# Spectral stage of a small transformer tower: mix of 64 instead of 128 columns per frequency

## The chip, the cores and the metric

The kernel is one program on one core of one Trainium2 chip. The time is device microseconds of that core, from one launch. Engines: PE (TensorE) multiplies matrices into PSUM, DVE (VectorE) and ACT (ScalarE) work on tiles and copy PSUM out to SBUF, POOL (GpSimd) does some element work, SP (SyncE) issues DMAs. PE runs at one of two granted clocks, 1.2 and 2.4 GHz; the profile shows the share granted (0.5 or 1.0).

## The reference, cut to what matters

The program computes a vision tower: token selection, attention, a mixture of experts, a spectral layer, a tree of linear nodes. Only the spectral layer (`_stu_forward`) is changed. It works on 4 sequences of 2049 tokens (a class token and 2048) with 64 channels, as the cut-down reference shows:

```
v_f = jnp.fft.rfft(eig_vecs, n=n, axis=0)                 # 24 filters of 512 taps
u_f = jnp.fft.rfft(inputs, n=n, axis=1)
conv = jnp.fft.irfft(v_f[None, :, :, None] * u_f[:, :, None, :], n=n, axis=1)[:, :l]
x_tilde = (conv * (eig_vals ** 0.25)[None, None, :, None]).reshape(b, l, k * d)
delta_phi = x_tilde @ m_phi                               # (24 * 64) x 64
deltas = delta_phi + ar_u                                 # ar_u: three shifted products with m_u
...   # then a recurrence over t with two 64 x 64 matrices m_y
```

The kernel takes the filters into the frequency domain, multiplies there by one complex 64x64 matrix per frequency (the mix of the 24 filters with m_phi), and goes back, in windows of 512 tokens with 1024-point transforms.

## The kernel before, in words

The program is a row of stages; each stage (`stage_stu` is the spectral one) is a block in which every engine runs its own list of instructions, with semaphores between them. The order of each engine's list is the order written in its section.

Frequencies are 512, in four groups `ft` of 128, and eight halves `h` of 64 (`h // 2` is the `ft`). Tokens are 4 sequences `b`, each of 4 windows and a tail, so 20 columns `c` (`NC`). Real and imaginary parts lie on partitions 0 to 63 and 64 to 127 of a tile: a contraction over 128 partitions sums a channel's real and imaginary products.

- Start. POOL zeroes nine tiles in order (L1977 to L1985), each with a count on the semaphore `init`; XF and V4 are the last two. SP waits for all nine (L1932) before it loads the input U (in the space of A's second part), small weights, the forward table F (2 MB) and m_phi. PE turns the tokens (L2009), makes the three shifted products (L2015), and the filters' spectrum (L2022). DVE scales that into V4, four versions (L2219 on). SP loads the inverse table G (2 MB) after that (L1947).
- `forward(ft, b)` (L2034): 32 matmuls, each issued as two PE instructions, into one of two PSUM banks `pS`. ACT copies the result to Xs (`keep`, L2166), DVE adds neighbouring windows into XF (`fold`, L2238 to L2244) and frees the bank.
- `mix(h, q)` (L2050): 64 matmuls of 24x64 weights and 64 columns, on 4 row and 2 column groups of PE, into the four banks `pA`. ACT and DVE copy one half each to A (`mix_out`, L2176 and L2254), 128x1024. A has two parts, by the parity of `h`. A holds, per frequency, 128 output columns: 64 for the real and 64 for the imaginary result.
- `products(h, q)` (L2066): 16 matmuls, for 16 frequencies, with 20 token columns as weights and 128 columns of A moving, on 4 column groups, into a bank `pP` (two in turn). ACT copies it to Yf (`product_out`, L2185).
- After four quarters SP stores Yf to DRAM by frequency (L1951, four DMAs, in pieces of 512 B), waits, and loads it back with the frequencies on partitions (YT, L1958, 64 rows of 10 KB). Before the load it waits until PE no longer reads the YT of the `ft` before.
- `inverse(ft, n)` (L2080): one window (8 instructions of 512 columns) from YT and G into a bank `pS`, for both halves of an `ft` together; DVE adds it into ACC (`add`, L2271). `n` = 8 are the tails.

PE's list (L2083 to L2098) is: four forwards of `ft` 0, the four quarters of mix 0, and then for each half and quarter

```
if h + 1 < NH:
    mix(h + 1, q)
products(h, q)
if h % 2 == 1 and h // 2 + 1 < NFT:
    forward(h // 2 + 1, q)
for ft, n in back.get((h, q), []):
    inverse(ft, n)
```

`back` puts the inverse windows of `ft` into quarters 2 and 3 of half 2 ft + 2 and 0 to 2 of half 2 ft + 3; those of the last `ft` come at the end. ACT's and DVE's lists follow the same order. A DVE or PE instruction that waits holds back all that stands behind it on that engine; so do SP's waits hold back its DMAs. After the last inverse come the recurrence's steps (L2100 on) and the next stages, which the change does not touch.

## Time and profile before

| | before |
|---|---|
| time, three runs | 3992.28 us median (3991.89 to 3999.98) |
| span of the profiled execution | 3983.6 us |
| spectral stage in it, from the first memset to the last sum | 3016.5 to 3447.7 us |
| PE busy | 3170.2 us, 80% |
| DVE, ACT busy | 2693.7 us, 68%; 2270.3 us, 57% |
| mean granted clock of PE | 0.903 |

The profile is of one execution; its own time is known as the span, from the first instruction to the last, and the time of a run has some microseconds around it. Busy time of PE counts matmuls that overlap as one. Start times in the rows are microseconds from the start of the span, "x" is a count of instructions, and what stands in brackets is the idle time of the engine ahead of the row and what ended it.

### The profile page before, as it was taken

How to read it: one execution, taken by the hardware profiler on the slowest of the kernel's cores; microseconds unless marked ns; L12 is line 12 of the kernel's file. 1: busy time of each engine (PE TensorE's matmuls, PEld its weight loads, DVE VectorE, ACT ScalarE, POOL GpSimd, SP SyncE). 2: the span in 40 equal slices, each digit the busy share in tenths (PEclk: the TensorE clock that was granted, in tenths of full speed). 3: DMA queues.
4: the chain of work that ended last, by engine and by line, in shares of the span. 5: the costliest groups of instructions: out<-in, count | busy, mean ns of one | idle time of the engine just before them, and what ended most of it. 6: DMA issues, size and time to landing. Idle time of an engine off the chain costs nothing. (4 is left out here: it accounts for less than half of the span.)

```text
span 3983.6 us, 59548 instructions
## 1 busy us (share of the span) xinstructions
PE 3170.2 (80%) x21786; PEld 1537.6 (39%) x21787; DVE 2693.7 (68%) x4547; ACT 2270.3 (57%) x4791; POOL 685.6 (17%) x680
## 2 busy tenths in 40 slices
PE   4549999999999999847888878659996898663485
PEld 4323333333333333224444434223223775552353
DVE  3629999999999999838787878324442343375496
ACT  2139999999899999834555555613332321121243
POOL 0311111111111111120000000024421000203654
PEclk9979999999999999968998989869997798866798
DMA  2041112111111111030000000153324113261112
GB/s 48 6 117 22 22 22 52 32 22 31 32 22 22 36 40 22 1 99 6 9 12 7 13 4 10 47 105 74 69 63 111 30 36 69 52 158 44 33 34 59
DMA packets 114668, 168.34 MB, mean 42 GB/s; under 512 B 67635, under 2 KB 92596, under 8 KB 106444
## 3 DMA queue, kind: packets, MB, share of 16 engines
q1 hardware_dynamic: 99764, 153.24, 17.1%
q0 software_dynamic: 5248, 5.71, 0.5%
q10 hardware_dynamic: 9393, 5.88, 0.5%
q8 instruction: 166, 2.72, 0.3%
q14 instruction: 97, 0.79, 0.1%
HBM read 86.55 MB, written 40.19 MB: 32 GB/s over the span
## 5 line engine op out<-in xcount | busy, mean ns | idle before, releaser
L1038 DVE TENSOR_REDUCE att_NM<-att_ring 121x1 f32<-121x1024 f32 x1088 | 1253.6, 1213 | 85.3 <-PE att_ring L878 84.5
L958 ACT ACTIVATE att_ring<-att_ring,att_NM 121x1024 f32<-121x1024 f32 x1088 | 1184.3, 1089 | 68.2 <-DVE att_NM L1038 64.4
L876 PE MATMUL att_ring<-att_q,att_k 64*121 64x512 f32 x2176 | 1142.3, 628 | 67.0 <-ACT att_ring L958 41.0
L878 PE MATMUL att_ring<-att_q,att_k 64*121 64x512 f32 x2176 | 1142.2, 628 | 0.0
L876 PEld LDWEIGHTS att_ring<-att_q,att_k 64*121 64x121 f32 x2176 | 330.3, 180 | 770.5 <-ACT att_ring L958 607.7
L1412 ACT ACTIVATE gqa_PT<-gqa_ring 121x484 f32<-121x484 f32 (+3 forms) x912 | 359.2, 450 | 197.8 <-PE gqa_ring L1339 131.3
L1456 DVE TENSOR_REDUCE gqa_NM<-gqa_ring 121x1 f32<-121x484 f32 (+1 forms) x720 | 374.8, 578 | 117.7 <-PE gqa_ring L1316 77.6
L878 PEld LDWEIGHTS att_ring<-att_q,att_k 64*121 64x121 f32 x2176 | 330.3, 180 | 0.0
L1339 PE MATMUL gqa_ring<-gqa_QS,gqa_KS 128*121 128x484 bf16 (+3 forms) x912 | 270.0, 326 | 35.9 <-ACT gqa_PT L1412 23.1
L1316 PE MATMUL gqa_ring<-gqa_KS,gqa_QS 128*121 128x484 bf16 (+1 forms) x720 | 252.5, 375 | 41.2 <-ACT gqa_PT L1412 19.1
L1796 DVE TENSOR_TENSOR moe_hh<-moe_sg,moe_p 128x484 f32<-128x484 f32 x204 | 134.1, 657 | 201.4 <-ACT moe_sg L1733 201.4
L1733 ACT ACTIVATE moe_sg<-moe_p 128x484 f32<-128x484 f32 x204 | 117.0, 573 | 219.8 <-PE moe_p L1690 219.8
L1690 PE MATMUL moe_p<-moe_fs,moe_W 64*64 64x484 f32 (+1 forms) x544 | 219.3, 611 | 19.0 <-POOL moe_xw L1643 19.0
L1691 PE MATMUL moe_p<-moe_xw,moe_W 64*64 64x484 f32 (+1 forms) x544 | 219.2, 610 | 0.0
L958 ACT ACTIVATION_READ_ACCUMULATOR att_ring<-att_ring,att_NM 121x1 f32 x1088 | 211.4, 194 | 0.0
L1353 PE MATMUL gqa_pA<-gqa_PT,gqa_V 121*32 121x484 f32 (+3 forms) x1824 | 183.0, 475 | 5.7 <-DVE gqa_YT L1490 4.9
L1339 PEld LDWEIGHTS gqa_ring<-gqa_QS,gqa_KS 128*121 128x121 bf16 x912 | 121.1, 142 | 160.5 <-ACT gqa_PT L1412 69.0
L735 POOL TENSOR_TENSOR att_pr<-att_q,att_k 128x2049 f32<-128x2049 f32 x16 | 72.2, 4510 | 606.8 <-PE att_ring L852 576.6
L744 POOL TENSOR_TENSOR att_WV<-att_VW,att_at 121x2176 f32<-121x2176 f32 x16 | 61.3, 3833 | 634.6 <-DVE att_at L1016 574.2
L2611 ACT ACTIVATE tree_pq<-tree_pL,tree_xt 128x64 f32<-128x64 f32 x384 | 88.9, 314 | 109.1 <-DVE tree_both L2723 107.3
L1316 PEld LDWEIGHTS gqa_ring<-gqa_KS,gqa_QS 128*121 128x121 bf16 x720 | 103.0, 146 | 120.6 <-ACT gqa_PT L1412 37.7
L1275 POOL COPY gqa_TK<-gqa_PB 121x128 bf16<-121x128 bf16 (+1 forms) x120 | 27.4, 277 | 692.8 <-DVE gqa_PB L1451 692.8
(459 smaller groups left out, 4778.7 us busy)
## 6 DMA issues: line engine op xcount, KB each, us to landing
moe_xw<-route_weights SPq DMA_DIRECT2D x17, 968.0 KB, 7.3
att_k<-att_k SPq DMA_DIRECT2D x32, 512.2 KB, 6.9
att_q<-att_q SPq DMA_DIRECT2D x32, 512.2 KB, 8.3
n_T<-h SPq DMA_DIRECT2D x40, 192.0 KB, 4.2
by_freq<-stu_Yf SPq DMA_DIRECT2D x32, 160.0 KB
stu_YT<-by_freq SPq DMA_DIRECT2D x8, 640.0 KB, 5.5
moe_fs<-x_moe SPq DMA_DIRECT2D x4, 1028.5 KB, 10.5
sel_X<-in_x SPq DMA_DIRECT2D x4, 1024.0 KB
```

The source lines that it names most:

```text
L876: nc.tensor.matmul(to[0:TT, 0:512], lo[0:64, par, TT * t:TT * t + TT], mlo[0:64, par, CK * ck:CK * ck + 512], start=True, stop=True)
L878: nc.tensor.matmul(to[0:TT, 512:1024], hi[64:128, par, TT * t:TT * t + TT], mhi[64:128, par, CK * ck + 512:CK * ck + 1024], start=True, st ...
L958: nc.scalar.activation(to[0:TT, :], to[0:TT, :], ACT.Exp, bias=NM[0:TT, turn % 2, g, ck:ck + 1], accum_out=SS[0:TT, turn % 2, g, ck:ck + 1 ...
L1038: nc.vector.tensor_reduce(NM[0:TT, turn % 2, g, ck:ck + 1], slot("score", turn, n)[0:TT, :], AX.X, ALU.max, negate=True).then_inc(S["max_r ...
L1316: ins = nc.tensor.matmul(to[0:T, 0:T * k], QS[:, par, h, T * t:T * t + T], KS[:, par, h // 2, GW * kg:GW * kg + T * k], start=True, stop=n ...
L1339: ins = nc.tensor.matmul(to[0:T, 0:T * k], KS[:, par, h // 2, T * s:T * s + T], QS[:, par, h, T * t0:T * (t0 + k)], start=True, stop=(s != ...
L1353: nc.tensor.matmul(pA[32 * i:32 * i + 32, o:o + T * k], V1[:, par, s, i // 2, :], PT[:, H * (n % QUADS) + i, 0:T * k], start=(s == 0), sto ...
L1412: nc.scalar.activation(PT[:, i % (QUADS * H), 0:T * k], bank("scores", n, h)[0:T, 0:T * k], ACT.Exp).then_inc(S["exped"], 1)
L1456: nc.vector.tensor_reduce(NM[:, u % 2, h, t % 4, kg:kg + 1], bank("maximum", n, 0)[0:T, 0:T * k], AX.X, ALU.max, negate=True).then_inc(S[" ...
L1690: nc.tensor.matmul(p1[cols, n % 3, 0:MC], W13[lo, g, cols], fs[lo, MC * i:MC * i + MC], start=True, stop=True).then_inc(S["up1"], 1)
L1691: nc.tensor.matmul(p3[cols, n % 3, 0:MC], W13[hi, g, cols], xw[hi, i % 3, :, e, :], start=True, stop=True).then_inc(S["up3"], 1)
L1796: nc.vector.tensor_tensor(hh[:, n % 4, :], sg[:, n % 3, :], p3[:, n % 3, 0:MC], ALU.mult).then_inc(S["hid_ready"], 1)
```

## The change

Per frequency, A now holds 64 columns in place of 128, because only one product with the mixed filters is kept for each of real and imaginary contraction rows; instead the token spectra are kept in two orders in XF (`v` = 0: as they are; `v` = 1: real and imaginary parts exchanged, one of them negated), so that 40 token columns are the weights of the products and give real and imaginary results. Mix runs per `ft` in four quarters of 32 matmuls with 128 columns. V is two versions (V2). `fold` gains two DVE operations that write the second order across partitions, behind a wait on DVE itself; for frequency 0 and 512 (in `ft` 0) three small ones more. Forwards of the next `ft` stand in the even half, mixes from its last quarter on in the odd one (`mix_at`). Tables F and G share one tile: the inverse table is loaded in four pieces of 512 KB, each once the forwards of that `ft` are done, three of them behind YT loads on SP. The store of Yf is two DMAs with rows of 8 KB, the load of YT two DMAs in pieces of 256 B. The filters' working space moves into A. The memsets of XF and V4 are gone.

```diff
-    fwd = fwd.reshape(4, 128, 1024).transpose(1, 0, 2).reshape(128, 4096)
+    fwd = fwd.reshape(4, 128, 2, 4, 128).transpose(1, 3, 0, 2, 4).reshape(128, 4096)
...
+    NO = 64
-    V4 = r.sb("V4", [128, 4, 512])
+    V2 = r.sb("V2", [128, 2, 512])
     lam = r.sb("lam", [128, 4])
-    F = r.sb("F", [128, 4, 2, 512])
-    G = r.sb("G", [128, NFT, 2, 512])
-    ev = G[:, 0, 0, 0:4 * K].rearrange("p (a k) -> p a k", a=4)
-    ev4 = G[:, 0, 1, :].rearrange("p (a j k) -> p a j k", a=4, j=4)
+    tab = r.sb("tab", [128, NFT, 1024])
+    F = lambda ft: tab[:, ft, :].rearrange("p (a i f) -> p a i f", a=4, i=2)
+    G = lambda ft: tab[:, ft, :].rearrange("p (i t) -> p i t", i=2)
     ul = r.sb("ul", [128, B, 2])
     uz = r.sb("uz", [128, B])
-    XF = r.sb("XF", [128, 2, NF, NC])
+    XF = r.sb("XF", [128, 2, NF, 2, NC])
     Xs = r.sb("Xs", [128, 1 + NW, NF])
-    Yf = r.sb("Yf", [128, 2, 16, 128])
-    YT = r.sb("YT", [128, NC, 128])
-    A = r.sb("A", [128, 2, FH, 128])
+    Yf = r.sb("Yf", [128, 2, 32, NO])
+    YT = r.sb("YT", [128, 2 * NC, NO])
+    A = r.sb("A", [128, 2, NF, NO])
...
+    first_half = A[:, 0, :, :].rearrange("a f o -> a (f o)")
+    ev = first_half[:, 0:4 * K].rearrange("p (a k) -> p a k", a=4)
+    ev4 = first_half[:, 512:1024].rearrange("p (a j k) -> p a j k", a=4, j=4)
...
-    NINIT, NSMALL = 9, 12
+    NINIT, NSMALL = 7, 12
...
-            if h % 2 == 1 and h // 2 + 1 < NFT:
+            if h % 2 == 0 and h // 2 + 1 < NFT:
...
+    mix_at = {3: 0, 4: 1, 5: 2, 6: 3}
+    def mixes(h, q):
+        return [(h // 2 + 1, mix_at[4 * (h % 2) + q])] if h // 2 + 1 < NFT and 4 * (h % 2) + q in mix_at else []
...
+            def inverse_table(ft):
+                sp.wait_ge(S["v_ready"], 2)
+                sp.wait_ge(S["forward"], 32 * B * (ft + 1))
+                sp.dma_start(tab[:, ft, :], tables[:, 4096 + 1024 * ft:4096 + 1024 * (ft + 1)]).then_inc(S["inv_loaded"], 16)
+            inverse_table(0)
             for h in range(NH):
                 sp.wait_ge(S["y_out"], 4 * (h + 1))
-                for j in range(4):
-                    sp.dma_start(by_freq[FH * h + 16 * j:FH * h + 16 * j + 16, :, :].rearrange("f c o -> c f o"),
-                                 Yf[32 * j:32 * j + NC, h % 2, :, :]).then_inc(S["yd_stored"], 16)
-                sp.wait_ge(S["yd_stored"], 64 * (h + 1))
+                for j in range(2):
+                    sp.dma_start(by_freq[h, j, :, :, :], Yf[64 * j:64 * j + 2 * NC, h % 2, :, :]).then_inc(S["yd_stored"], 16)
+                sp.wait_ge(S["yd_stored"], 32 * (h + 1))
                 if h > 0:
-                    sp.wait_ge(S["yt_loaded"], 16 * h)
+                    sp.wait_ge(S["yt_loaded"], 32 * h)
                 if h >= 2:
                     sp.wait_ge(S["inverse"], PER_FT * (h // 2))
-                sp.dma_start(YT[FH * (h % 2):FH * (h % 2) + FH, :, :], by_freq[FH * h:FH * h + FH, :, :]).then_inc(S["yt_loaded"], 16)
+                for j in range(2):
+                    rows = slice(FH * (h % 2) + 32 * j, FH * (h % 2) + 32 * j + 32)
+                    sp.dma_start(YT[rows, :, :], by_freq[h, j, :, :, :].rearrange("c f o -> f c o")).then_inc(S["yt_loaded"], 16)
+                if h % 2 == 0 and h // 2 + 1 < NFT:
+                    inverse_table(h // 2 + 1)
...
-            first(nc.gpsimd.memset(XF[:, :, :, :], 0.0))
-            first(nc.gpsimd.memset(V4[:, :, :], 0.0))
...
+                for i in range(4):
                     for j in range(4):
-                        o = 32 * q + 8 * j + i
                         for half in range(2):
-                            nc.tensor.matmul(pA[64 * half:64 * half + 64, j, FH * i:FH * i + FH], M4[32 * j:32 * j + K, :, o % 64],
-                                             V4[32 * j:32 * j + K, 2 * (o // 64) + half, FH * h:FH * h + FH],
+                            nc.tensor.matmul(pA[64 * half:64 * half + 64, j, NF * i:NF * i + NF], M4[32 * j:32 * j + K, :, 16 * q + 4 * j + i],
+                                             V2[32 * j:32 * j + K, half, NF * ft:NF * ft + NF],
...
-                for i in range(4):
-                    for j in range(4):
-                        f = 16 * j + 4 * q + i
-                        nc.tensor.matmul(pP[32 * j:32 * j + NC, n % 2, 128 * i:128 * i + 128], XF[:, h // 2 % 2, FH * (h % 2) + f, :], A[:, h % 2, f, :],
+                for i in range(8):
+                    for j in range(2):
+                        f = FH * (h % 2) + 32 * j + 8 * q + i
+                        nc.tensor.matmul(pP[64 * j:64 * j + 2 * NC, n % 2, NO * i:NO * i + NO],
+                                         XF[:, ft % 2, f, :, :].rearrange("p v c -> p (v c)"), A[:, ft % 2, f, :],
...
-                            nc.tensor.matmul(out[64 * half:64 * half + 64, :], YT[:, (NW + 1) * (2 * half + p) + w, 64 * i:64 * i + 64],
-                                             G[:, ft, i, 0:width], start=(i == 0), stop=(i == 1)).then_inc(S["inverse"], 1)
+                            nc.tensor.matmul(out[64 * half:64 * half + 64, :], YT[:, NC * i + (NW + 1) * (2 * half + p) + w, :],
+                                             G(ft)[:, i, 0:width], start=(i == 0), stop=(i == 1)).then_inc(S["inverse"], 1)
...
             for h in range(NH):
                 for q in range(4):
-                    if h + 1 < NH:
-                        mix(h + 1, q)
                     products(h, q)
-                    if h % 2 == 1 and h // 2 + 1 < NFT:
+                    if h % 2 == 0 and h // 2 + 1 < NFT:
                         forward(h // 2 + 1, q)
+                    for ft, n in mixes(h, q):
+                        mix(ft, n)
                     for ft, n in back.get((h, q), []):
                         inverse(ft, n)
...
-                nc.scalar.copy(A[:, h % 2, :, 32 * q:32 * q + 16].rearrange("p f o -> p o f"),
-                               pA[:, 0:2, :].rearrange("p j (i f) -> p (j i) f", f=FH)).then_inc(S["a_out_act"], 1)
+                nc.scalar.copy(A[:, ft % 2, :, 16 * q:16 * q + 8].rearrange("p f o -> p o f"),
+                               pA[:, 0:2, :].rearrange("p j (i f) -> p (j i) f", f=NF)).then_inc(S["a_out_act"], 1)
...
-                nc.scalar.copy(Yf[:, h % 2, 4 * q:4 * q + 4, :], pP[:, n % 2, :].rearrange("p (f o) -> p f o", f=4)).then_inc(S["y_out"], 1)
+                nc.scalar.copy(Yf[:, h % 2, 8 * q:8 * q + 8, :], pP[:, n % 2, :].rearrange("p (f o) -> p f o", f=8)).then_inc(S["y_out"], 1)
...
-            scaled = lambda out, i, cols, sign: nc.vector.tensor_scalar(out, pP[:, i, cols], lam[:, 2:3], sign, ALU.mult, ALU.mult).then_inc(S["v_out"], 1)
-            every, but_first, first = slice(0, 512), slice(1, 512), slice(0, 1)
-            scaled(V4[:, 0, :], 0, every, 1.0)
-            scaled(V4[:, 1, but_first], 1, but_first, -1.0)
-            scaled(V4[:, 2, but_first], 1, but_first, 1.0)
-            scaled(V4[:, 3, but_first], 0, but_first, 1.0)
-            scaled(V4[:, 3, first], 1, first, 1.0)
-            dve.wait_ge(S["tail_ready"], 1)
-            dve.wait_ge(S["v_out"], 5)
-            nc.vector.memset(V4[:, 1:3, 0:1], 0.0).then_inc(S["v_out"], 1)
+            for i, sign in enumerate((1.0, -1.0)):
+                nc.vector.tensor_scalar(V2[:, i, :], pP[:, i, :], lam[:, 2:3], sign, ALU.mult, ALU.mult).then_inc(S["v_out"], 1)
...
+                here = slice(c, c + NW + 1)
+                re, im, par = slice(0, 64), slice(64, 128), ft % 2
+                nc.vector.tensor_tensor(XF[:, par, :, 0, c:c + NW].rearrange("p f w -> p w f"), Xs[:, 0:NW, :],
                                         bank("forward", ft, b).rearrange("p (w f) -> p w f", w=NW), sign)
-                ins = nc.vector.tensor_scalar(XF[:, ft % 2, :, c + NW], Xs[:, NW, :], uz[:, b:b + 1], None, sign)
+                ins = nc.vector.tensor_scalar(XF[:, par, :, 0, c + NW], Xs[:, NW, :], uz[:, b:b + 1], None, sign)
                 if ft == 0:
                     ins.then_inc(S["tail_ready"], 1)
                     dve.wait_ge(S["tail_ready"], b + 2)
-                    ins = nc.vector.tensor_scalar(XF[64:128, 0, 0:1, c + NW], Xs[64:128, NW, 0:1], ul[64:128, b, 1:2], None, ALU.add)
+                    ins = nc.vector.tensor_scalar(XF[im, 0, 0:1, 0, c + NW], Xs[im, NW, 0:1], ul[im, b, 1:2], None, ALU.add)
+                ins.then_inc(S["own_ready"], 1)
+                dve.wait_ge(S["own_ready"], n + 1)
+                nc.vector.tensor_scalar(XF[im, par, :, 1, here], XF[re, par, :, 0, here], -1.0, None, ALU.mult)
+                ins = nc.vector.tensor_copy(XF[re, par, :, 1, here], XF[im, par, :, 0, here])
+                if ft == 0:
+                    ins.then_inc(S["crossed"], 1)
+                    dve.wait_ge(S["crossed"], 2 * b + 1)
+                    nc.vector.memset(XF[re, 0, 0, 1, here], 0.0)
+                    nc.vector.tensor_scalar(XF[im, 0, 0, 1, here], XF[im, 0, 0, 0, here], -1.0, None, ALU.mult).then_inc(S["crossed"], 1)
+                    dve.wait_ge(S["crossed"], 2 * b + 2)
+                    ins = nc.vector.memset(XF[im, 0, 0, 0, here], 0.0)
                 ins.then_inc(S["folded"], 1)
...
-    by_freq = scratch("by_freq", (512, 20, 128))
+    by_freq = scratch("by_freq", (8, 2, 40, 32, 64))
```

## Rows read from the trace of the kernel before

**Rows 1.** stretches: us, busy by engine (PE, PEld, DVE, ACT, POOL), clock, DMA
```profile
3077.80:3115.90 38.10, 29.34 (x901) 28.44 (x904) 16.77 (x22) 9.82 (x8) 0.00 (x0) 0.77 0.16 58
3115.90:3170.50 54.60, 52.57 (x1541) 46.86 (x1543) 21.54 (x16) 21.81 (x20) 0.00 (x0) 0.79 0.18 37
3170.50:3239.50 69.00, 65.57 (x1621) 49.60 (x1622) 26.55 (x25) 21.52 (x20) 0.00 (x0) 0.90 0.21 43
3239.50:3304.60 65.10, 62.57 (x1624) 48.75 (x1618) 26.51 (x25) 21.38 (x20) 0.00 (x0) 0.95 0.20 42
3304.60:3342.60 38.00, 34.36 (x722) 20.67 (x720) 13.40 (x13) 12.00 (x12) 0.00 (x0) 0.91 0.23 46
3102.40:3105.40 3.00, 3.00 (x128) 2.85 (x128) 0.00 (x0) 0.00 (x0) 0.00 (x0) 0.50 0.02 5
```

**Rows 2.** timeline of the start: start us, duration us, engine, line
```profile
3018.68 4.36 POOL L1984 MEMSET stu_XF<- 128x5120 f32 x1
3023.11 1.80 POOL L1985 MEMSET stu_V<- 128x2048 f32 x1
3024.94 0.63 SPq L1935 DMA_DIRECT2D stu_A<-x_stu  x1
```

**Rows 3.** timeline of the first fold, a mix copy, a mix
```profile
3081.62 0.58 ACT L2166 COPY stu_Xs<-stu_pS 128x512 f32<-128x512 f32 x1 [32.08 <-PE stu_pS L2034]
3082.24 1.22 DVE L2238 TENSOR_TENSOR stu_XF<-stu_Xs,stu_pS 128x512 f32<-128x512 f32 x1 [1.19 <-ACT stu_Xs L2166]
3083.28 0.32 DVE L2240 TENSOR_SCALAR stu_XF<-stu_Xs,stu_uz 128x128 f32<-128x128 f32 x1
3100.36 1.87 ACT L2176 COPY stu_A<-stu_pA 128x1024 f32<-128x1024 f32 x1 [3.32 <-PE stu_pA L2050]
3102.38 3.06 PE L2050 MATMUL stu_pA<-stu_V,stu_M 24*64 24x64 f32 x128 [2.18 <-DVE stu_A L2254]
```

**Rows 4.** timeline of PE in halves 1 and 6
```profile
3138.21 1.91 PE L2066 MATMUL stu_pP<-stu_A,stu_XF 128*20 128x128 f32 x32
3140.05 4.83 PE L2034 MATMUL stu_pS<-stu_F,stu_uT 128*64 128x128 f32 x64
3152.39 3.00 PE L2050 MATMUL stu_pA<-stu_V,stu_M 24*64 24x64 f32 x128
3155.31 1.07 PE L2066 MATMUL stu_pP<-stu_A,stu_XF 128*20 128x128 f32 x32
3156.31 3.71 PE L2034 MATMUL stu_pS<-stu_F,stu_uT 128*64 128x128 f32 x64
3324.77 5.37 PE L2080 MATMUL stu_pS<-stu_G,stu_YT 128*64 128x512 f32 x24
```

**Rows 5.** forms of DVE in SBUF: count, busy us, mean ns
```profile
L2303 DVE COPY stu_A<-stu_A 128x242 f32<-128x242 f32 x2 | 0.5, 284 | 0.0
L309 DVE TENSOR_SCALAR sel_S<-sel_VR 128x128 f32<-128x128 f32 x1 | 0.2, 227 | 0.1
```

**Rows 6.** timeline of SP and PE at the end of the halves
```profile
3341.00 0.45 SPq L1958 DMA_DIRECT2D stu_YT<-by_freq  x1
3342.63 3.83 SPq L1951 DMA_DIRECT2D by_freq<-stu_Yf  x4
3349.94 0.45 SPq L1958 DMA_DIRECT2D stu_YT<-by_freq  x1
3355.68 16.91 PE L2080 MATMUL stu_pS<-stu_G,stu_YT 128*64 128x512 f32 x80 [13.81 <-issue]
```

**Rows 7.** timeline of the tree's load of by_token
```profile
3954.91 10.22 SPq L2449 DMA_DIRECT2D tree_GA<-by_token  x4
3960.52 1.29 DVE L2730 TENSOR_TENSOR tree_GA<-tree_GA,tree_HT 121x1088 f32<-121x1088 f32 x1 [8.28 <-DMA tree_GA<-by_token]
3963.93 1.29 DVE L2730 TENSOR_TENSOR tree_GA<-tree_GA,tree_HT 121x1088 f32<-121x1088 f32 x1 [2.12 <-DMA tree_GA<-by_token]
```

**Rows 8.** DMA issues: count, KB each, us to landing
```profile
stu_G<-in_dft SPq DMA_DIRECT2D x1, 2048.0 KB, 8.7
```

More of the change, by code:

```diff
@@ L2278, in _ @@
                     for q in range(4):
[L2279 to L2281 removed]
+                        if h % 2 == 0 and h // 2 + 1 < NFT:
                             fold(h // 2 + 1, q)
+                        for ft, n in mixes(h, q):
+                            mix_out(ft, n)
                         for ft, n in back.get((h, q), []):
```

68 lines of the change are left out of this document (31 added, 37 removed).

## The prediction

> **What bounds the kernel now.** I read the page's lines on engines and on the chain of waits first: the chain that ended last lies in the later tree stage, so it says nothing of the stage that changes, but the stages follow one another behind barriers, and what this stage saves the program saves. I then cut the spectral stage by landmarks [rows 1]: where a quarter's products begin in halves 0, 2, 4 and 6, and where the last product is copied out (3342.6). From 3077.8 to 3304.6 PE is busy for 210 of 227 us, DVE for 91 and ACT for 75: PE bounds it, except in the first stretch (29 of 38 us), where mix and copy take turns on the one set of banks. Then the timeline of single steps: the start [rows 2], the first folds and copies [rows 3], PE's steps at either clock [rows 4], the end of the halves [rows 6]. A mix of 128 instructions takes 3.00 us at the full granted clock and 3.06 at half (clock 0.50 there) [rows 1, 3, 4], so it is bound by instructions (23 ns each), not by columns, while products (1.07 and 1.91) and forward transforms (3.71 and, half of it at the low clock, 4.83) go by columns [rows 4]. Durations are from an execution with a span of 3983.6 us; the median of three runs is 3992.28, 8.7 us of it outside the span, and I take the sum off the median.
>
> **Part by part.** Where a number is a landmark difference, it is of before [rows 1].
>
> *Start.* Two memsets of POOL go: XF (4.36 us) and V (1.80), the last two before SP may load [rows 2]. The loads start 3024.94 - 3018.68 = 6.3 us earlier, and nothing else is issued there. All up to the first forward transform hangs on these loads, so -6.3 (bounds -5 and -6.3, if a load lands no earlier by all of it).
>
> *V* falls from five scalings and a memset to two scalings. DVE waits for the first kept spectrum behind it, so 0.
>
> *Mix.* It is issued 16 times instead of 32, with 64 instructions instead of 128, of 128 columns instead of 64. At 23 ns an instruction it is 1.5 us. Doubled columns cost nothing as long as eight tiles share them; the low-clock row proves only that 64 columns fit in 24 ns, so 128 might need 47, and the mix stay at 3.0. I take 1.5 (1.5 to 3.0). The copies keep 128x1024 a piece, 1.87 us, and halve in number on ACT and DVE.
>
> *Products* keep their 32 instructions: 64 columns on two column tiles instead of 128 on four, the same work per tile; 1.07 and 1.9 (to 1.25, if loading 40 columns of weights shows).
>
> *Fold.* Two DVE operations of 64x640 in SBUF are new, from partitions to other partitions, in runs of 5 elements. No row shows them. Low end: 128 elements take 227 ns and 242 take 284 [rows 5], 0.5 ns each, so 0.48 us. High end: the fold's own strided write, 512 in 1.22 us [rows 3], 2.4 ns each, so 1.5. I take 0.6, nearer the copies, since the runs are not single elements. From kept spectrum to folded then is 1.04 + 0.36 (the two operations of now, start to start, [rows 3]) + 0.05 for the new wait + 1.1 = 2.6 us, with the copy in front of it (0.6, [rows 3]) 3.3. A quarter of an even half holds products and forward, 1.07 + 3.71 = 4.8 on PE: hidden. In ft 0 there are the 64x1 operation and three small ones on top, for which I allow 0.6: 3.9 per transform, more than PE's 3.5, so folds set the pace: last fold 19.2 us after the first forward starts. Behind the waiting DVE stands its half of mix copy 0, and PE's second mix waits for that.
>
> *First stretch, 38.1 before.* Copy 0 ends at 21.1. Each further mix is 1.5 plus 0.25 to the copy, 1.87, and 0.1 back to PE [rows 3]: 3.74. Three make 32.3, and products begin, with no mix of the next half in front. -5.7 (bounds -6.5 and +4: folds at 1.5, mixes at 3.0).
>
> *Halves 0 and 1, 54.6 before.* First quarter at the low clock, 1.9 + 4.83; three at 4.85: 21.3 to the end of forward (1,3). DVE folds for 3.3 us, copies mix (1,0) for 1.9: only at +5.3 may the next mix start (its wait stands in PE's queue, nothing else is left in this half). Three periods of 3.74: products of half 2 at 37.7. -16.9.
>
> *Halves 2 and 3, 69.0 before.* On PE: 8 products 8.6, 4 forward 14.8, 4 mixes 6.0, 8 inverse windows at 5.37/3 = 1.79 and the tail 0.6, 14.9 [rows 4]; sum 44.3. The first quarter is at the low clock (+1.9), and walking the queues I find 2.4 of waits (0.9 for the fourth inverse's bank, whose sum stands on DVE behind fold and mix copy; 0.35 for a forward's bank behind a fold; 0.45 for the last mix copy; 0.1 between each of seven steps); before it was 69.0 - 65.6 = 3.4 [rows 1]. 48.6, so -20.4.
>
> *Storing and loading between halves.* Before: four stores of 320 pieces of 512 B, then a load of 64 rows of 10 KB: 7.3 and 5.7 us [rows 6]. After: two stores with 8 KB rows, then 2560 pieces of 256 B. The nearest row for these is the tree's read of by_token, in pieces of 256 B: 2057 of them (121 x 17) land 5.6 us after the issue, 2057 more 3.4 us later [rows 7]. 2560 make 6.2 (bounds 5.2 and 14.6; the latter has them cost what the pieces of the stores cost, 1280 in 7.3). Stores I take at 6.2 (5 to 7.3). The pair stays at 12.4, and behind half 1 it is hidden: it ends 12.0 us after the first products of half 2 (the last copy-out lies 0.4 before them), and the first inverse is wanted after 6.7 + 4.85 + 1.07 + 3.71 = 16.3, 4 us later.
> By "DMA: Bandwidth & Descriptors" of the Trainium skill (Specifications), a transfer under 512 B misses the line rate, as the engine reads, modifies and writes. The row above contradicts a heavy price: 514 KB in 3.4 us is some 150 GB/s. By the rule taken as a halving of the rate (an estimate), loads would take about 3 us more and the time would be some 17 us over the forecast. The third rival is what such a price does here.
>
> *Table loads.* One of 2 MB becomes four of 512 KB; 2 MB took 8.7 [rows 8], so about 2 each. The first waits on SP for the forwards of ft 0, with the stores of half 0 behind it, which are wanted much later: 0. The others stand behind the loads of halves 0, 2 and 4, and the last two so in front of the stores of halves 3 and 5. Those loads themselves wait for the last inverse of the ft before, at a time X; products of the next half start at X + 1.5. Chain: loads of the even half to X + 5.5, table to X + 7.3, stores of the odd half to X + 12.6, its loads to X + 18.7. The inverse is wanted at X + 1.5 + 14.5 = X + 16 while there are forwards to do (three quarters), and with halves 6 and 7, which have neither forward nor mix, at X + 5.
>
> *Halves 4 and 5, 65.1 before:* 44.3, the same waits 2.4, and 2.7 for that chain: 49.4, -15.7. *Halves 6 and 7, 38.0 before:* 17.2 from first products to the first inverse; then 3.5 and 1.9 at the low clock after idling, 1 to recover, and 17.8 as from 3324.8 to 3342.6 before [rows 4, 6]: 41.4, +3.4. Before, mixes filled this wait; that cover is gone. *End, 13.1 before:* the loads of half 6 are in flight when the stores of half 7 start, as before, but longer: +1.2. From there all is as it was.
>
> Sum: -6.3 - 5.7 - 16.9 - 20.4 - 15.7 + 3.4 + 1.2 = -60.4. 3992.3 - 60.4 = 3932.
>
> **Rivals.** 1. *Folds become the bound.* The crossings take 1.5 each, the chain of copy and fold 5.1 against PE's 4.85. Price: 8 in the first stretch, 3 in each of three others, 17: 3949. For it: every strided write of DVE here is slow [rows 3]; against: they stride by single elements. By "SBUF — State Buffer" of the Trainium skill (SBUF: two separate sides), each step to a new line of 16 bytes costs extra; a run of 20 bytes touches two lines or more, which stands between my two ends; no row here shows such runs.
> 2. *The mix does not shrink*: columns bind at 128, 16 x 1.5 = 24, less 3 that hide behind the first folds: 3953. For: nothing excludes it at the low clock; against: at the full clock a column costs half.
> 3. *Slow pieces of 256 B.* The loads are on the path in the chains of halves 2-3, 4-5, 6-7, two each, and once behind 4 us: d more per load costs 7d - 4. At the upper bound (d = 8.4) it is 55, and the gain is gone: 3987.
> 4. *The other side, slower.* The same place, past its turning point: 7d - 4 = 60 at d = 9.2, that is loads of 15.4 us. At 18 us (d = 11.8) it is 4011. It needs 6 ns a piece where [rows 7] show under 3, latency included, and where even the pieces of the stores take 5.7.
> 5. *The change doesn't do what it says*: the start isn't set by the memsets, or the clock stays low through halves 2 to 5 for want of dense work: 16 products at 0.84 more and 8 forwards at 1.1 more or above cost 22 at least: 3954. PE stays busy for nine tenths there, as in the stretches of before with 0.90 and 0.95 [rows 1].
>
> **How the numbers follow.** Forecast 0.62, with 3915 to 3944 of its own: loads that do not queue as above give 11 back, folds at 0.8 take 5. Rival 1 0.12, rival 2 0.08, rival 5 0.07, rival 3 0.08 (half of it under 3970), rival 4 0.03. Range 3913 to 3965: what it leaves out is the dear end of rival 3, rival 4 and a rest. What a measurement here can tell from no change is about 0.2%, 8 us; only the dear end of rival 3 falls into that and only rival 4 beyond it: faster 0.94, same 0.03, slower 0.03.
>
> **What would show it.** SP's first load behind the memsets 2 us after the first of them and not 8; mixes as 64 PE instructions in 1.5 us; fold's crossings at about 0.6 us; products of half 2 some 29 us earlier than before, of half 4 some 49; PE idle for over 10 us before the first inverse of halves 6 and 7; YT loads landing in 5 to 7 us. Wrong would be: loads over 10 us, crossings over 1 us, a mix of 3 us, a clock under 0.8 in halves 2 to 5, or any stretch after 3373 that changes by more than a microsecond.

## The result, and the profile after

The changed kernel takes 3921.70 us (median of 4 runs, 3918.23 to 3923.81) beside 3992.25 us before, a ratio of 0.9817, 95% interval [0.9803, 0.9831]: 70.6 us quicker. The forecast was 3932, its range 3913 to 3965.

Time of a run and span of its profile differ by about 1.8 us in every later run; the 8.7 us that the prediction placed outside the span were mostly a profiled execution of before that was some 7 us quicker than the median. So I read the change from landmarks inside the stage, as in [rows 1]. "Stage" below is the time from its first memset to the first copy of the recurrence: 3016.51 to 3373.03 before, 356.52 us; 3025.18 to 3310.16 after, 284.98; difference -71.5. All else in these two profiles took 3627.1 and 3637.0.

The same stretches after, one row each, with the start in front and the end behind; columns: us, busy of PE, PEld, DVE, ACT, POOL with instruction counts, granted clock, DMA share, GB/s. Rows two to six answer to [rows 1]:

```profile
3025.18:3079.66 54.48, 34.83 (x114) 19.16 (x114) 5.83 (x11) 8.33 (x18) 1.78 (x7) 0.79 0.47 112
3079.66:3113.28 33.62, 22.76 (x513) 20.92 (x513) 20.09 (x38) 9.88 (x8) 0.00 (x0) 0.79 0.06 18
3113.28:3150.55 37.27, 33.98 (x769) 32.06 (x769) 16.71 (x20) 13.86 (x16) 0.00 (x0) 0.78 0.24 52
3150.55:3195.41 44.86, 43.25 (x848) 32.65 (x849) 21.97 (x29) 14.83 (x17) 0.00 (x0) 1.00 0.21 49
3195.41:3244.14 48.73, 44.93 (x849) 33.37 (x849) 21.99 (x29) 14.82 (x17) 0.00 (x0) 0.96 0.32 67
3244.14:3280.16 36.02, 24.13 (x336) 13.74 (x336) 5.67 (x9) 5.01 (x9) 0.00 (x0) 0.81 0.41 88
3280.16:3310.16 30.00, 16.22 (x80) 6.13 (x80) 5.58 (x10) 0.00 (x1) 0.00 (x0) 0.77 0.69 133
```

PE's busy time in the five stretches of [rows 1] falls from 244.4 to 169.1 us, more than the 64.3 by which these stretches shorten (264.8 to 200.5). From the first forward on, most of what is left idle on PE stands in three places: the first stretch (33.62 - 22.76 = 10.9), the wait in halves 6 and 7 (36.02 - 24.13 = 11.9), and the end (30.00 - 16.22 = 13.8), where it waited 13.81 us before the change too [rows 6].

| stretch | before | after | measured | forecast |
|---|---|---|---|---|
| start, to the first forward | 61.33 | 54.48 | -6.9 | -6.3 |
| to products of half 0 | 38.02 | 33.62 | -4.4 | -5.7 |
| halves 0, 1 | 54.6 | 37.27 | -17.3 | -16.9 |
| halves 2, 3 | 69.0 | 44.86 | -24.2 | -20.4 |
| halves 4, 5 | 65.1 | 48.73 | -16.4 | -15.7 |
| halves 6, 7, to the last copy-out | 38.0 | 36.02 | -2.0 | +3.4 |
| to the last inverses | 13.1 | 13.34 | +0.3 | +1.2 |
| last inverses | 17.35 | 16.66 | -0.7 | 0 |

The start after, beside [rows 2]: first and last memset, first load.

```profile
3025.18 0.10 POOL L1995 MEMSET stu_A<- 128x4 f32 x1 [12.34 <-POOLq L61]
3027.19 0.11 POOL L2001 MEMSET stu_ACC<- 128x16 f32 x1
3027.33 0.63 SPq L1944 DMA_DIRECT2D stu_A<-x_stu  x1
```

First fold, mix copy and mixes after, beside [rows 3]; L2258 and L2259 are the two crossings:

```profile
3084.06 1.15 DVE L2249 TENSOR_TENSOR stu_XF<-stu_Xs,stu_pS 128x512 f32<-128x512 f32 x1 [2.82 <-ACT stu_Xs L2183]
3085.64 0.50 DVE L2258 TENSOR_SCALAR stu_XF<-stu_XF 64x640 f32<-64x640 f32 x1
3086.15 0.50 DVE L2259 COPY stu_XF<-stu_XF 64x640 f32<-64x640 f32 x1
3087.80 1.15 DVE L2249 TENSOR_TENSOR stu_XF<-stu_Xs,stu_pS 128x512 f32<-128x512 f32 x1 [0.71 <-ACT stu_Xs L2183]
3098.38 1.87 DVE L2276 COPY stu_A<-stu_pA 128x1024 f32<-128x1024 f32 x1
3100.39 2.16 PE L2066 MATMUL stu_pA<-stu_V,stu_M 24*64 24x128 f32 x64 [4.15 <-DVE stu_A L2276]
3104.70 2.15 PE L2066 MATMUL stu_pA<-stu_V,stu_M 24*64 24x128 f32 x64 [2.16 <-DVE stu_A L2276]
```

A crossing takes 0.49 to 0.50 us, a fold 3.74 from start to start, and from one mix to the next it is 4.31: 2.15 for the mix, 1.87 for the copy, the rest the way there and back. PE, beside [rows 4]: one quarter of half 0, the first two mixes of the next group, and halves 6 and 7:

```profile
3119.15 1.07 PE L2082 MATMUL stu_pP<-stu_A,stu_XF 128*40 128x64 f32 x32
3120.05 3.68 PE L2051 MATMUL stu_pS<-stu_tab,stu_uT 128*64 128x128 f32 x64
3123.54 1.07 PE L2082 MATMUL stu_pP<-stu_A,stu_XF 128*40 128x64 f32 x32
3132.43 1.75 PE L2066 MATMUL stu_pA<-stu_V,stu_M 24*64 24x128 f32 x64
3137.51 2.16 PE L2066 MATMUL stu_pA<-stu_V,stu_M 24*64 24x128 f32 x64 [2.31 <-DVE stu_A L2276]
3244.14 2.88 PE L2082 MATMUL stu_pP<-stu_A,stu_XF 128*40 128x64 f32 x96 [0.70 <-ACT stu_A L2193]
3258.27 3.68 PE L2097 MATMUL stu_pS<-stu_tab,stu_YT 128*64 128x512 f32 x8 [11.25 <-issue]
3263.29 5.33 PE L2097 MATMUL stu_pS<-stu_tab,stu_YT 128*64 128x512 f32 x24
```

A quarter of products and forward is 3123.54 - 3119.15 = 4.39 us from start to start, though the durations sum to 4.75: the next group's instructions start before the last of the group in front ends. And SP in the same halves (L1966 stores, L1974 loads YT, L1960 a table), beside [rows 6]:

```profile
3242.64 1.00 SPq L1974 DMA_DIRECT2D stu_YT<-by_freq  x2
3243.74 1.17 SPq L1960 DMA_DIRECT2D stu_tab<-in_dft  x1
3244.95 0.75 SPq L1966 DMA_DIRECT2D by_freq<-stu_Yf  x2
3252.43 0.99 SPq L1974 DMA_DIRECT2D stu_YT<-by_freq  x2
3280.19 1.42 SPq L1966 DMA_DIRECT2D by_freq<-stu_Yf  x2
3287.12 1.00 SPq L1974 DMA_DIRECT2D stu_YT<-by_freq  x2
```

A store or load of one half is two DMAs of 320 KB. The store of half 5 goes out 1.2 us after the table, not behind its landing (the three tables land 7.2 us after their issue in the median); it lands 7.5 us later, and the load 5.8 after that, when PE starts its inverse (3258.27).

### The profile page after: what moved, and what is told of

Its sections match the earlier page's. It is cut to its first block and busy times, and to the rows that moved or that the text cites. A ratio compares the mean times of both kernels' runs of the same rounds, so it can differ in the third digit from the quotient of the medians.

```text
span 3922.0 us, 53384 instructions
## 1 busy us (share of the span) xinstructions
PE 3101.6 (79%) x18714; PEld 1481.8 (38%) x18715; DVE 2676.7 (68%) x4571; ACT 2243.6 (57%) x4775; POOL 679.6 (17%) x678
## 3 DMA queue, kind: packets, MB, share of 16 engines
q8 instruction: 142, 2.33, 0.3%
## 5 line engine op out<-in xcount | busy, mean ns | idle before, releaser
L1038 DVE TENSOR_REDUCE att_NM<-att_ring 121x1 f32<-121x1024 f32 x1088 | 1255.0, 1219 | 85.3 <-PE att_ring L878 84.6
```

Of the source, the lines that this page charges most:

```text
L1038: nc.vector.tensor_reduce(NM[0:TT, turn % 2, g, ck:ck + 1], slot("score", turn, n)[0:TT, :], AX.X, ALU.max, negate=True).then_inc(S["max_r ...
```

## The experiments

The ratios are to the kernel before on the same chip in the same series, with 95% intervals. Stage and rest are from one profile each; the rest came out anywhere from 3626.2 to 3638.9 us, so a difference of a few us is read from the stage.

| run | ratio | stage | against |
|---|---|---|---|
| two memsets less (on before) | 0.9974 [0.9963, 0.9984] | 349.63 | before, -6.9 |
| mix in 64 columns | 0.9883 [0.9868, 0.9898] | 309.62 | after, +24.6 |
| crossings three times | 0.9886 [0.9870, 0.9901] | 308.57 | after, +23.6 |
| second YT | 0.9810 [0.9797, 0.9824] | 282.18 | after, -2.8 |
| second YT, later inverses | 0.9742 [0.9729, 0.9755] | 253.65 | after, -31.3 |
| forwards in the odd half | 0.9808 [0.9794, 0.9821] | 288.85 | after, +3.9 |
| pieces on the store | 0.9816 [0.9803, 0.9830] | 285.06 | after, +0.1 |
| mix of half the columns | one run | 282.12 | after, -2.9 |
| mixes earlier | 0.9777 [0.9763, 0.9790] | 268.10 | after, -16.9 |
| both | 0.9723 [0.9709, 0.9736] | 241.66 | after, -43.3 |
| mixes as many as before | 0.9997 [0.9988, 1.0006] | 358.22 | after, +73.2 |
| changed kernel again | 0.9817 [0.9803, 0.9830] | 283.00 | after, -2.0 |

**Two memsets less**, on the kernel before:

```diff
-                first(nc.gpsimd.memset(XF[:, :, :, :], 0.0))
-                first(nc.gpsimd.memset(V4[:, :, :], 0.0))
```

> The kernel before without its last two memsets (XF and V4), nothing else changed. Theory (the start hangs on the nine memsets alone): the two take 4.36 and 1.80 us ahead of the first load, so the kernel is 6.2 us quicker than before, and no landmark after the first forward transform moves by more than 0.5 us against the one in front of it. Rival (the loads or the filter spectrum set the start, and the 6.9 us that the stage's start gained in the changed kernel come from the smaller V and table loads): 0 to 3 us quicker.

The stage is 6.9 us shorter, 6.8 of it in front of the first forward (61.33 to 54.55); the other stretches stay within 1.3, not the 0.5 that I had asked for. In its timeline the load follows the seventh memset at once:

```profile
3023.27 0.12 POOL L1983 MEMSET stu_ACC<- 128x16 f32 x1
3023.42 0.63 SPq L1935 DMA_DIRECT2D stu_A<-x_stu  x1
```

So this alone is all that the changed kernel gained at its start. (By ratio it is 10.4 us, 6.4 to 14.8: the rest differs between executions.)

**Mix in 64 columns:**

```diff
+                                for s in range(0, NF, 64):
-                                nc.tensor.matmul(pA[..., NF * i:NF * i + NF], M4[...], V2[..., NF * ft:NF * ft + NF], ...)
+                                    ins = nc.tensor.matmul(pA[..., NF * i + s:NF * i + s + 64], M4[...], V2[..., NF * ft + s:NF * ft + s + 64], ...)
```

> The changed kernel with each mix matmul split in two of 64 columns: 128 instructions a quarter as before, same result, same order. Theory (the halved mix earns a third of the gain): a mix takes 3.0 us again instead of 1.75 (2.15 at the low clock); of 16 mixes the two that run beside a fold cost nothing, 14 x 1.25 = 17 us slower than the changed kernel, about 3939 us. Rival (the new order and the halved copies earn it, and PE's mix lies beside the copies): at most 5 us slower, 3927 us or less.

24.6 us longer: the rival falls, and the theory's size with it. Its mix takes 3.54, not 3.0:

```profile
3133.76 3.55 PE L2067 MATMUL stu_pA<-stu_V,stu_M 24*64 24x64 f32 x128
3178.54 3.54 PE L2067 MATMUL stu_pA<-stu_V,stu_M 24*64 24x64 f32 x128
```

14 x (3.54 - 1.75) = 25.1, close to the 24.6 measured; at the low clock it is 3.71 us against 2.15. Why 128 instructions of 64 columns take 3.54 us here and 3.00 before [rows 4] isn't settled; the order in which they visit the tiles differs (here two in a row go to one).

**Mix of half the columns:**

```diff
-                                nc.tensor.matmul(pA[..., NF * i:NF * i + NF], ..., V2[..., NF * ft:NF * ft + NF],
+                                nc.tensor.matmul(pA[..., NF * i:NF * i + 64], ..., V2[..., NF * ft:NF * ft + 64],
```

> The changed kernel with each mix matmul over 64 of its 128 columns (half of the mixed filters is left out; copies keep their size), for the length of a mix of 64 instructions alone. Theory (128 columns bind in part, which is what made 1.75 us of the forecast 1.5): 1.5 us, 23 ns an instruction as in the kernel before, at both clocks. Rival (27 ns is what an instruction costs in this order, columns do not count at the full clock): 1.75 us.

1.64 at the full clock, 1.70 where it stood at 2.15:

```profile
3093.16 1.70 PE L2066 MATMUL stu_pA<-stu_V,stu_M 24*64 24x64 f32 x64 [4.25 <-DVE stu_A L2276]
3161.35 1.64 PE L2066 MATMUL stu_pA<-stu_V,stu_M 24*64 24x64 f32 x64
```

Neither theory is right: 64 columns more cost 0.11 us per mix at the full clock and 0.45 at the low one. Of the 0.25 by which the forecast's 1.5 was short, 0.14 has nothing to do with columns; halving 3.00 us for half the instructions was already too low.

**Mixes as many as before**, and of 128 instructions:

```diff
-        mix_at = {3: 0, 4: 1, 5: 2, 6: 3}
+        mix_at = {n: n for n in range(8)}
+        order = lambda ft, n: n if ft == 0 else 8 * ft - 4 + n
+        quarter = lambda ft, n: n if ft == 0 else n // 2
...
```

> The changed kernel with the work of the mix as before the change: from the second group on eight mixes and pairs of copies per group, one in each quarter (every one of the four done twice, same result), each of 128 instructions of 64 columns; the first group four, as many as stood there before. Theory (mix and its copies are what earned all but the start: 24.6 us of stage length for the instructions of a mix by an earlier run, the number of mixes and copies for the rest): 12 more mixes of 3.5 us, 42, less 3 to 5 beside other work in halves 0 and 1, and the 24.6: 58 to 64 us longer than the changed kernel in the stage, 3982 us. Rival (the halved copies, the stores and the split table earn a part of their own): less than 50 us.

73.2 us longer, 9 over the theory's upper end: the whole gain is gone and more, though the start is still the short one. Its stretches of halves 2 and 3 and of halves 4 and 5 come out 2.8 and 6.8 us above those of before [rows 1], with PE busy for 97% of them (95 and 96% before):

```profile
3179.48:3251.30 71.82, 69.82 (x1616) 57.62 (x1617) 30.52 (x33) 22.34 (x20) 0.00 (x0) 0.88 0.20 41
3251.30:3323.18 71.88, 69.87 (x1617) 58.89 (x1617) 30.55 (x33) 22.29 (x20) 0.00 (x0) 0.88 0.22 47
```

Stores, loads, tables and folds of the changed kernel are all in it. They show no gain of their own: the start, and mix with its copies, are the gain. A gain or loss of a few us by the others, hidden under the 8.6 us by which this run overshoots (358.22 against 349.63), is not excluded. That the stage is 1.7 above that of before, with a start 6.9 shorter, has the slower mix in it (28 x 0.54 = 15, against four mixes of 3.0 fewer than before); the rest of the 8.6 is not split.

**Crossings three times**, with their own waits:

```diff
+                    for again in range(2):
+                        nc.vector.tensor_scalar(XF[im, par, :, 1, here], XF[re, par, :, 0, here], -1.0, None, ALU.mult).then_inc(S["again"], 1)
+                        nc.vector.tensor_copy(XF[re, par, :, 1, here], XF[im, par, :, 0, here]).then_inc(S["again"], 1)
+                        dve.wait_ge(S["again"], 4 * n + 2 * again + 2)
```

> The changed kernel with the two DVE operations that cross the partitions issued three times per fold (same result), 2.1 us more per fold, which is the price that the first rival of the prediction put on them (1.5 us each instead of the measured 0.49). Theory (the rival's working was sound, only its size of 1.5 us was not): about 7 us in the first stretch and 3 in each of three even halves, with 2 at the mix copy behind each: 17 us slower than the changed kernel, 3939 us. Other theory (behind the first stretch folds lie beside PE's work with room to spare): 7 to 9 us slower, all of it before the first products.

23.6 us: 8.3 in the first stretch, 5.6 in halves 0 and 1, 7.4 in 2 and 3, 1.9 in 4 and 5. The first rival was real and dearer than its 17; only the size that decides it, 1.5 us, was 0.5. The place where it bites is the second mix of a group, whose bank waits for a copy that stands behind a fold on DVE (2.31 us before it in the changed kernel):

```profile
3151.49 2.15 PE L2066 MATMUL stu_pA<-stu_V,stu_M 24*64 24x128 f32 x64 [6.05 <-DVE stu_A L2280]
```

**Pieces on the store:**

```diff
-                        sp.dma_start(by_freq[h, j, :, :, :], Yf[...])
+                        sp.dma_start(by_freq[h, j, :, :, :].rearrange("f c o -> c f o"), Yf[...])
-                        sp.dma_start(YT[rows, :, :], by_freq[h, j, :, :, :].rearrange("c f o -> f c o"))
+                        sp.dma_start(YT[rows, :, :], by_freq[h, j, :, :, :])
...
-    by_freq = scratch("by_freq", (8, 2, 40, 32, 64))
+    by_freq = scratch("by_freq", (8, 2, 32, 40, 64))
```

> The changed kernel with the 256-byte pieces on the store of Yf in place of the load of YT, which then reads rows of 10 KB. Theory (a piece costs much the same on either side): store and load together stay at 11.5 to 14 us, within 3 us of the changed kernel. Rival from the trace of before (there the store with 512-byte pieces took 7.3 us, the one with 8 KB rows takes 5.7; pieces dear on the store): 2 us or more on each pair, of which four are waited for: 8 us slower or more. The opposite, 4 us quicker or more, would show that the pieces on the load cost more than was priced (third rival of the prediction).

The stage is the same to 0.1 us. The pair of half 5 ends 13.85 us after its issue (3236.11 to 3249.96), 13.3 in the changed kernel (3244.95 to 3258.27):

```profile
3236.11 4.58 SPq L1966 DMA_DIRECT2D by_freq<-stu_Yf  x2
3244.89 0.78 SPq L1974 DMA_DIRECT2D stu_YT<-by_freq  x2
3249.96 3.68 PE L2097 MATMUL stu_pS<-stu_tab,stu_YT 128*64 128x512 f32 x8 [11.33 <-issue]
```

The pieces are not free, though; their price moves with them. The store of half 0, with nothing beside it, takes 6.8 us with pieces (below), and SP's issue of it 2.33; with rows, in the changed kernel, it is 5.7 and 0.66; the loads land in 4.4 us with rows and in 5.2 with pieces (medians of 16). So the pieces of 256 B cost about 1 us here on either side.

```profile
3121.80 2.33 SPq L1966 DMA_DIRECT2D by_freq<-stu_Yf  x2
3128.56 0.78 SPq L1974 DMA_DIRECT2D stu_YT<-by_freq  x2
```

**Second YT:**

```diff
+        YU = uT[:, :, :, :].rearrange("p a t k -> p (a t k)")[:, 0:2 * NC * NO].rearrange("p (c o) -> p c o", o=NO)
+        YTs = lambda ft: YU if ft == 2 else YT
-                    if h >= 2:
-                        sp.wait_ge(S["inverse"], PER_FT * (h // 2))
+                    if h // 2 == 2:
+                        sp.wait_ge(S["forward"], 32 * B * NFT)
+                    elif h >= 2:
+                        sp.wait_ge(S["inverse"], PER_FT * (1 if h // 2 == 1 else 2))
...   # load and inverse windows use YTs(ft) in place of YT
```

> The changed kernel with YT of the third frequency group in the space of the turned tokens, which are dead by then, so that its loads (halves 4 and 5) and those of halves 6 and 7 no longer wait for the inverse windows just ahead of them. Same order on PE. The prediction had the chain of halves 6 and 7 start at X, the end of those windows. Theory from the trace of the changed kernel (what PE waits for before the inverse of the third group is store and load of half 5, issued at the end of half 5 whatever X is; the wait at X only lets a load and a table share the queues with that store): 2 to 4 us quicker than the changed kernel, and still about 9 us of PE idle there. Rival (the chain from X sets it, as predicted): that idle time goes, 9 us quicker or more.

2.8 us shorter, and 8.53 of idle time stay. Of the parts, halves 6 and 7 give 2.7 and the end 1.2; the 2.3 of halves 4 and 5 lie within what two profiles of the changed kernel differ by there (the last run below), and halves 2 and 3 are 1.8 longer. So the total is hardly more than the 2 us or so to which a stage is known, and it is the idle time left that decides:

```profile
3242.68 0.67 SPq L1968 DMA_DIRECT2D by_freq<-stu_Yf  x2
3248.39 0.98 SPq L1978 DMA_DIRECT2D stu_uT<-by_freq  x2
3253.73 3.68 PE L2101 MATMUL stu_pS<-stu_tab,stu_uT 128*64 128x512 f32 x8 [8.53 <-issue]
```

With nothing beside it the store of half 5 takes 5.7 instead of 7.5. So the predicted chain of halves 6 and 7 (from X, the last inverse of the group before) did not set that time: the round trip of half 5 does, whenever half 5 ends.

**Second YT and later inverses**, which puts work into that round trip:

```diff
+        later = {(2, 3): (0, 1), (3, 0): (1, 3), (3, 1): (3, 4), (3, 2): (4, 6), (4, 0): (6, 7), (4, 1): (7, 8), (4, 2): (8, 9)}
-        for ft in range(NFT - 1):
-            for (h, q), (n0, n1) in back_at.items():
+        for ft in range(NFT - 2):
+            for (h, q), (n0, n1) in (later if ft == NFT - 3 else back_at).items():
...
+        back[NH - 1, 3] = [(NFT - 2, n) for n in range(ND - 1)]
```

> The second YT as in the run before, and on PE the inverse windows of the second and third frequency groups later: three windows and the tails of the second group among the products of half 6, all of the third group's behind the products of half 7, so that they stand in PE's list where it waited for store and load of halves 5 and 7 (8.5 and 12.8 us idle in the run before, 2.6 more before the second group's first). Theory (the round trip of the spectra through DRAM is all that PE waits for there, and work put in front of it covers it): those 24 us go, less about 2, and some 2 us of low clock behind the idle time: 24 to 28 us quicker than the changed kernel, about 3896 us. Rival (DVE's sums, two banks and SP's queue take over, or the chain moves later as a whole): 10 to 14 us quicker, 3909 us.

31.3 us shorter, and by ratio 30 below the changed kernel. (Among the products of half 6 stand two windows and the tails, not three windows.) From the products of half 4 on, PE's idle time falls by 25.3 us (29.5 to 4.1) and its busy time by 6.5 (85.3 to 78.8), where the theory had put 2 for the low clock: the granted clock is 1.00 throughout, and was 0.96, 0.81 and 0.77 in the changed kernel's three stretches. How much of the 6.5 is the clock is not separated. PE after the products of half 7:

```profile
3241.92 14.37 PE L2103 MATMUL stu_pS<-stu_tab,stu_uT 128*64 128x512 f32 x80 [1.67 <-issue]
3257.68 14.37 PE L2103 MATMUL stu_pS<-stu_tab,stu_YT 128*64 128x512 f32 x80 [1.39 <-DMA stu_YT<-by_freq]
```

**Forwards in the odd half** (the condition `h % 2 == 0` turned to `h % 2 == 1` in all five places):

> The changed kernel with the forward transforms of the next group in the odd half, as before the change, and with them their copies, folds and the table load behind; the mixes stay where the change put them. Theory (the place of the forwards is worth little on PE's sum of work, but in the odd half the last copy and fold, 3 us, stand in front of the next products with nothing beside them): about 2 us gained in halves 0 and 1, where the forwards fill the gaps between mixes, 3 lost at each of halves 2, 4 and 6: 5 us slower (0 to 10) than the changed kernel, 3927 us. Rival (the order made the extra gain: fold, mix copy and sum of a quarter then queue up on DVE): 15 us slower or more.

3.9 us longer, but by other parts than thought: -2.0 in halves 0 and 1, +8.8 in 2 and 3 (3.27 for the fold and 4.88 for a table that now comes late), +3.3 in 4 and 5, -6.8 in 6 and 7, where the wait for the fold runs beside the round trip.

```profile
3139.06 2.88 PE L2082 MATMUL stu_pP<-stu_A,stu_XF 128*40 128x64 f32 x96 [3.27 <-DVE stu_XF L2259]
3146.82 3.68 PE L2097 MATMUL stu_pS<-stu_tab,stu_YT 128*64 128x512 f32 x8 [4.88 <-DMA stu_tab<-in_dft]
```

**Mixes earlier:**

```diff
-        mix_at = {3: 0, 4: 1, 5: 2, 6: 3}
+        mix_at = {0: 0, 1: 1, 2: 2, 3: 3}
                 for b in range(B):
                     forward(0, b)
-                for q in range(4):
-                    mix(0, q)
+                    if b > 0:
+                        mix(0, b - 1)
+                mix(0, 3)
...   # ACT's and DVE's lists likewise
```

> The changed kernel with the mixes one by one between transforms: mix q of the first group behind its forward q + 1, and the mixes of each next group in the four quarters of the even half, behind that quarter's forward, in place of the last of the even half and three of the odd one. Same work on every engine. Theory (in the first stretch and in half 1 mix and its copies take turns on the one set of banks, 4.3 us a turn, and PE has too little beside them; 33.6 and 37.3 us): the first stretch falls to PE's sum, 4 x 3.7 + 4 x 1.7 = 21.5, with the last copy and the first fold about 25; halves 0 and 1 fall to 8 x 0.9 + 4 x 3.5 + 4 x 1.7 = 28, with waits 30; halves 2 and 3 stay; the inverse of the second group no longer waits 2.6 us: 16 to 19 us quicker than the changed kernel, 3904 us. Rival (fold, mix copy and sum on DVE become the bound where all stand in one quarter): 6 us quicker or less.

16.9 us shorter. The first stretch gave 4.8, not 8.6: the last mix still waits 4.16 us for a copy that stands behind the last fold. Halves 0 and 1 gave 5.7, 2 and 3 1.5, 4 and 5 5.4 (its 2.6 us wait is gone); 6 and 7 took 1.0 back. Of the 5.4, some 2 may be no more than the difference between executions there: beside the second profile of the changed kernel (283.00) the stage is 14.9 shorter.

```profile
3099.99 2.15 PE L2066 MATMUL stu_pA<-stu_V,stu_M 24*64 24x128 f32 x64 [4.16 <-DVE stu_A L2278]
```

**Both:**

> Both: the second YT with the later inverse windows, and the mixes earlier. Theory (the two lie in different stretches and add up): 30 us from the one and 15 to 18 from the other (the wait of 2.6 us is in both): 45 to 48 us quicker than the changed kernel, 3875 us. Rival (the shorter odd halves bring the waits for store and load back): 35 us quicker, 3887 us.

The stage falls to 241.66, 43.3 below the changed kernel, 2 less than the theory's lower end; the last inverses wait 2.47 us for their load. The median is 3884.3 against 3887.4 with the later inverses alone, and the intervals of the two ratios overlap; that the mixes add 12 us on top is read from the stage and not shown in the time.

**The changed kernel again:**

> The changed kernel itself, for a second profile. In the two profiles at hand all outside the spectral stage took 3637.0 us with the change and 3627.1 without, while the stage fell by 71.5. Theory (that difference is between executions, in stages that the change does not touch): the rest comes out anywhere from 3626 to 3639, as in the other runs, and the stage at 285.0 within 0.5; ratio to the kernel before 0.982. Rival (the change lengthens a later or an earlier stage, by code or memory placement): 3636 or more again.

The ratio repeats. The rest is 3634.2, inside the theory's span. Split at the stage, nearly all of the spread lies ahead of it: the stage starts at 3025.2 and 3023.4 us in the two profiles of the changed kernel, at 3016.5 and 3021.3 in those of the kernel before and of its memset run, and as early as 3015.2 in a run of the changed order (forwards in the odd half). Behind the stage the four have 611.8 and 610.9, 610.6 and 609.7: if the change costs anything there, it is 1 or 2 us. The stage is 2.0 shorter, which the theory did not allow; 2.2 of it lie in halves 4 and 5, so a stage, too, is known to some 2 us only. There PE idles 2.15 us before the first inverse and then needs 1.94 for it, where the first profile shows 2.63 and, at the low clock, 3.21:

```profile
3211.41 3.21 PE L2097 MATMUL stu_pS<-stu_tab,stu_YT 128*64 128x512 f32 x8 [2.63 <-issue]
```

## Why the prediction was right, and where it was not

**The main step held**: PE's own work bounds halves 0 and 2 to 5 (in half 1 mix and copy take turns), and a mix that is issued half as often with half the instructions takes that work away. Restoring the mix and its copies takes the whole gain back (+73.2), restoring the instructions of a mix a third of it (+24.6), the memsets are 6.9, the place of the forwards is worth 3.9. The stage fell by 71.5 where the parts of the forecast add up to 60.4; of these 11 us, 3.8 lie in halves 2 and 3 and 5.4 in halves 6 and 7.

**The start**, "-6.3 (bounds -5 and -6.3)", was -6.9: right within 0.6, and alone as large as with the change.

**Mix, "at 23 ns an instruction it is 1.5 us"**: mis-sized. 1.75 at the full and 2.15 at the low clock. Each turn of mix and copy is so 4.31 at the low clock, not 3.74: three turns in the first stretch are 1.7 us longer, as are three in half 1.

**Quarters, "three at 4.85"**: mis-sized the other way, 4.39. I added durations of pipelined groups; the distance from start to start was to be read. In halves 0 and 1 that and the mix cancel, so that -16.9 met -17.3 by luck. In halves 2 and 3 the same error, a first quarter at the full clock (1.00 in that stretch) where I had put 1.9 for the low one, and shorter waits (1.6 idle in place of 2.4) make 3.8 more than forecast.

**Folds**: 0.49 for a crossing, at the low end of 0.48 to 1.5; the period in the first stretch 3.74, forecast 3.9. By "SBUF — State Buffer" of the Trainium skill (SBUF: two separate sides), runs that touch more lines of 16 bytes cost extra; at 0.49 us, where the contiguous rows led to 0.48 [rows 5], no such price stands out here.

**Store and load**: "the pair stays at 12.4" was a little dear where a pair runs alone (5.7 + 5.3 to 5.8) and too cheap beside other transfers (13.3 in half 5, and 14.2 in half 3: a store of 6.9 and a load of 7.3). Loads land within 7.3 us of their issue and pieces of 256 B cost about 1 us a side, so rivals 3 and 4 (8.4 and 9.2 us more per load at their prices) fall. By "DMA: Bandwidth & Descriptors" of the Trainium skill (Specifications) a transfer under 512 B misses the line rate. The trace agrees that small pieces cost something (6.8 against 5.7 us for the store, 5.2 against 4.4 for the load), but 0.8 us per load and not the 3 of the prediction's estimate, and it shows no step at 512 B: the store of the kernel before, four DMAs in pieces of 512 B, took 6.8 with nothing beside it too (3135.61 to 3142.43).

**Halves 6 and 7, "+3.4"**: the step that failed. The wait is there (11.25 us, forecast "over 10") and the low clock behind it (3.68 us for eight instructions), but the chain was too long: I had the stores of the odd half wait for the table's landing, "stores of the odd half to X + 12.6, its loads to X + 18.7". SP only issues; the store went out at X + 2.5 and the inverse started at X + 15.8 (X = 3242.5). The single terms of that chain were short: a table priced at about 2 us took 7.2 to land, and a load and the store stand in it at 5.5 and 5.3 where the price given just ahead was 6.2; run side by side they still ended sooner. -3.1 from that, -2.3 from a shorter tail behind it, in which the "1 to recover" did not show: the windows behind the first quarter take 1.78 each at once (5.33 for three). That X itself does not matter was shown by the second YT.

**Halves 4 and 5, "2.7 for that chain"**: 2.63 idle, by luck. The inverse started at X + 17.6 and not X + 18.7 (X = 3193.8), and it was wanted at X + 15.0 and not X + 16, since the quarters in front are shorter. In the second profile the wait is 2.15. **The end**, +1.2: +0.3, with 6.9 for the store of half 7 and 6.4 for its load where [rows 6] have 7.3 and 5.7; and the last inverses were 0.7 quicker.

**"8.7 us outside the span"** was wrong as a reading, 1.8 to 1.9; since time and span were from different executions it told their spread. It did no harm, because differences were taken. The sign of being wrong "any stretch after 3373 that changes by more than a microsecond" is met by little or nothing: 610.6 us behind the stage before, 611.8 and 610.9 after.

Rivals 2 and 5 fell with the mix of 1.75 (2.15 at the low clock, not 3) and the clock of 1.00 and 0.96 in halves 2 to 5.

## What to carry to other kernels

For a stretch that PE bounds, add the distances from start to start of its groups, not their durations, and leave a margin where a group's time is halved with its instructions (1.64 us for half of 3.00 here, 1.75 with the wider columns). When work is taken off a bound engine, look for the waits that it was covering: here a trip through DRAM came out in halves 6 and 7 (11.25 us of idle time), beside the one at the end that stood there before (13.81, then 13.98). Work put in front of both (a second buffer in dead space, inverse windows later) brought 31 us more, while taking away the wait that seemed to cause the first brought 2.8, hardly more than two profiles of one kernel differ by. A DMA issued behind others shares the queues with them (7.5 us in place of 5.7 here), it does not wait for their end.

## What the runs showed of the hardware that was not expected

- 64 instructions on eight tiles of PE with 24x64 weights: 1.64 us with 64 columns and 1.75 with 128 at the granted clock of 1.0, 1.70 and 2.15 where it is 0.5. Twice the columns cost 7% at the one and 26% at the other. 128 instructions of 64 columns took 3.00 in one order and 3.54 in another.
- After 11.25 us without work PE's granted clock was 0.50: eight inverse instructions took 3.68 us, against 1.92 to 1.94 where it was 1.00; with the gap filled the stretch shows 1.00. After 2 to 2.6 us without work, before the first inverse of halves 4 and 5, it was not the same in every execution: 1.94 us in the second profile (2.15 idle) and with the second YT (2.05), 3.21 in the first profile (2.63), 3.52 with half the columns (2.10).
- A store of two DMAs of 320 KB in rows of 8 KB took 5.7 us alone and 6.9 to 7.5 beside a load or a table; in pieces of 256 B it took 6.8 alone, as long as four DMAs of 160 KB in pieces of 512 B (6.8).
